# A message layer taken behind the sum: W_ih x W2 multiplied once on chip, first-layer units summed by destination

**Profile.** How to read it: one execution, slowest core, us unless ns; L and a number is a source line. 1 busy time by engine, 2 the same in 40 slices (tenths; PEclk the granted TensorE clock), 3 DMA queues, 4 the chain that set the end, 5 groups by cost and what they waited for, 6 DMA issues and landing times. The chain is left out here.

```text
span 1334.3 us, 22886 instructions
## 1 busy us (share of the span) xinstructions
PE 1297.0 (97%) x6420; PEld 1093.0 (82%) x6420; DVE 948.4 (71%) x2129; ACT 749.6 (56%) x1745; POOL 820.2 (61%) x1117
## 2 busy tenths in 40 slices
PE   6999999999899999999999999999999999999996
PEld 4778888888688888888888888888888888888884
DVE  5577444336577778777777877777778778777875
ACT  4522332203576666666666666666666666666652
POOL 4211241200677777777777777777777777777761
PEclk9999999999899999999999999999999999999997
DMA  8222543256533334343433333343433333333420
GB/s 328 77 79 89 195 164 133 95 208 222 189 127 123 138 126 134 118 137 123 134 125 128 132 125 134 126 134 119 140 119 134 125 130 130 127 133 126 134 95 32
DMA packets 62864, 179.58 MB, mean 135 GB/s; under 512 B 9328, under 2 KB 9968, under 8 KB 62704
## 3 DMA queue, kind: packets, MB, share of 16 engines
q1 hardware_dynamic: 46912, 99.20, 21.5%
q0 software_dynamic: 15920, 79.97, 17.7%
HBM read 141.86 MB, written 37.29 MB: 134 GB/s over the span
## 5 line engine op out<-in xcount | busy, mean ns | idle before, releaser
L1630 PE MATMUL bank<-whh_hi,x_hi 128*128 128x512 f32 x948 | 377.3, 398 | 6.1 <-DVE x L1576 6.1
L1630 PE MATMUL bank<-whh_hi,x_lo 128*128 128x512 f32 x948 | 370.5, 391 | 0.0
L1630 PE MATMUL bank<-whh_lo,x_hi 128*128 128x512 f32 x948 | 370.0, 390 | 0.0
L1630 PEld LDWEIGHTS bank<-whh_hi,x_hi 128*128 128x128 f32 x948 | 178.3, 188 | 42.1 <-DVE x L1576 6.6
L1630 PEld LDWEIGHTS bank<-whh_hi,x_lo 128*128 128x128 f32 x948 | 178.2, 188 | 38.4
L1630 PEld LDWEIGHTS bank<-whh_lo,x_hi 128*128 128x128 f32 x948 | 178.6, 188 | 34.7
L1449 POOL TENSOR_TENSOR h_n<-h,n_gate 128x512 f32<-128x512 f32 x79 | 102.2, 1293 | 66.8 <-ACT n_gate L1500 66.8
L1391 POOL TENSOR_TENSOR rstd<-var_eps,minus_half 128x1 f32<-128x1 f32 x158 | 88.8, 562 | 64.6 <-DVE var_eps L490 64.6
L1382 POOL DMA_INDIRECT gates<-gates_in,slot_at x79 | 85.2, 1079 | 50.3 <-issue 50.3
L1538 DVE TENSOR_TENSOR h_lo<-bank,h_hi 128x512 fp32r<-128x512 f32 x79 | 54.7, 692 | 80.6 <-ACT h_hi L1491 80.6
L1443 POOL TENSOR_TENSOR n_pre<-r_hn,gates 128x512 f32<-128x512 f32 x79 | 101.8, 1289 | 13.4 <-POOL r_hn L1439 13.2
(11 more groups left out here) (188 smaller groups left out, 3101.7 us busy)
## 6 DMA issues: line engine op xcount, KB each, us to landing
xt<-in_x SPq DMA_DIRECT2D x79, 256.0 KB, 2.8
x_lo_raw<-in_x_cols SPq DMA_DIRECT2D x79, 256.0 KB, 2.6
out<-y SPq DMA_DIRECT2D x79, 256.0 KB, 2.0
gates_in<-g_out SPq DMA_DIRECT2D x16, 768.0 KB, 3.4
wih_lo_raw<-in_wih_t SPq DMA_DIRECT2D x4, 768.0 KB, 14.8
whh_rows<-in_whh SPq DMA_DIRECT2D x4, 768.0 KB, 6.8
whh_lo_raw<-in_whh_t SPq DMA_DIRECT2D x4, 768.0 KB, 7.6
gates_in<-late_out SPq DMA_DIRECT2D x6, 256.0 KB, 6.8
```

What stands on the lines that cost most here:

```text
L1630: last = pe.matmul(to[0:R, :], a[:, s, k * R:(k + 1) * R], w[:, k, q * D:(q + 1) * D], start=n == 0, stop=n == 3 * DK - 1)
```

**Timings so far.**

| what | value |
|---|---|
| measured, median of 3 | 1336.02 us (1335.94 to 1336.04) |
| the profiled execution's own time | 1336.07 us |
| its span | 1334.3 us |
| TensorE matmul busy | 1297.0 us, 97%, 6420 matmuls |
| TensorE weight load busy | 1093.0 us, 82% |
| VectorE busy | 948.4 us, 71% |
| ScalarE busy | 749.6 us, 56% |
| GpSimd busy | 820.2 us, 61% |
| TensorE busy 0 to 20 us, 340 to 360 us | 7.34 us, 15.20 us of 20 |
| granted TensorE clock, 340 to 360 and 360 to 380 us | 0.94 and 0.89 |

**Computes.**

```python
h = layernorm(x)                                  # 10000 x 512
m_in = concatenate([h[src], edge_attr], axis=1)   # 2500 edges x 640
m = relu(m_in @ W1.T + b1) @ W2.T + b2            # 512 units, then 512
agg = segment_sum(m, dst, num_segments=10000)
gi = agg @ W_ih.T + b_ih                          # 10000 x 1536
gh = h @ W_hh.T + b_hh
i_r, i_z, i_n = split(gi, 3);  h_r, h_z, h_n = split(gh, 3)
r = sigmoid(i_r + h_r);  z = sigmoid(i_z + h_z);  n = tanh(i_n + r * h_n)
h_new = (1 - z) * n + z * h
x = x + h + gamma * (h_new - run_mean) * rsqrt(run_var + eps) + beta
x = x + moe_ffn(layernorm(x))                     # 8 experts, top 2, and a shared one
```

**Patch.** The message's second layer and W_ih are both linear and only a sum lies between them. The new kernel multiplies W_ih by W2 once on chip, in place of W_ih's high and low parts, and sums relu(first layer) by destination instead of the full message. The first layer now computes rows of edges (128 edges x 512 units for one tile) instead of columns, b1 is added by VectorE from a row, and relu lies in ScalarE's and VectorE's splits. b2 becomes a row `v_row` = W_ih b2, made by 36 matmuls; each gate bank gets `v_row` times the number `deg` of rows of its group (or half group) with the same destination by one more VectorE pass. Product banks go from two to four, the two extra output slots of the last group go, and the order of work changes on all engines.

```diff
--- before.py
+++ after.py
...
@@ -544,18 +546,24 @@
         return g + len(HALVES)
     def bank_of_rows(g, j):
-        return bank[2 + (j if g == 0 else j % 2)]
-
-
-    SUM_BANKS = (0, 1, 4, 5)
-    LAST_BANKS = (3, 4, 1, 5, 6, 7)
+        return bank[2 + (j if g < 2 else j % 2)]
+
+    LAST_BANKS = (0, 1, 4, 5, 6, 7)
+
+    def bank_of_sums(g, f):
+        return bank[(0, 1, 6, 7)[f] if g == 0 else f]
+
+    def bank_of_v(q):
+        return bank[4 + q]
+
+    def bank_of_fused(q, i):
+        return bank[4 * (q % 2) + i]
...
@@ -563,13 +571,13 @@
     def bank_of(c, q):
         if c < EC - SUP:
-            return bank[6 + (3 * c + q) % 2]
+            return bank[4 + (3 * c + q) % 4]
         return bank[LAST_BANKS[(3 * (c - EC + SUP) + q) % len(LAST_BANKS)]]
     def banks_of(c):
-        return 2 if c < EC - SUP else len(LAST_BANKS)
+        return 4 if c < EC - SUP else len(LAST_BANKS)
...
@@ -809,29 +818,27 @@
                                bank_of_rows(g, j)[:, 0:DK * R].rearrange("p (k r) -> p k r", k=DK),
                                ACT.Copy).then_inc(t_hi, 1)
-            def layer1(g, b):
-                act.wait_ge(l1, DK * g + b + 1)
-                wait_from(act, l2, SUP * g)
-                act.activation(r_raw[:, b, :], bank[b % 2][:, 0:SW], ACT.Relu, bias=b1_col[:, b:b + 1])\
-                    .then_inc(relu_done, 1)
-                act.wait_ge(relu_done, DK * g + b + 1)
-                hi_of(r_hi[:, b, :], r_raw[:, b, :]).then_inc(r_hi_done, 1)
-
             def messages_hi(g, j):
                 act.wait_ge(msg_done, SUP * g + j + 1)
                 wait_from(act, agg, DK * g)
-                hi_of(msg_hi[:, j, :], msg_raw[:, j, :]).then_inc(msg_hi_done, 1)
+                act.activation(msg_hi[:, j, :], msg_raw[:, j, :], ACT.Relu).then_inc(msg_hi_done, 1)
             def sums_hi(g, f):
                 act.wait_ge(agg, DK * g + f + 1)
                 wait_from(act, g_prod, 3 * SUP * g)
-                act.activation(a_hi[:, f, :], bank[SUM_BANKS[f]][:, 0:SW], ACT.Copy).then_inc(a_hi_done, 1)
+                act.activation(a_hi[:, f, :], bank_of_sums(g, f)[:, 0:SW], ACT.Copy).then_inc(a_hi_done, 1)
             def wih_hi_of(k):
                 act.wait_ge(wih_in[k], 16)
                 if k == DK - 1:
                     act.wait_ge(bias_done, 1)
                 hi_of(wih_hi[:, k, :], wih_raw[:, k, :]).then_inc(wih_hi_done, 1)
+
+            def fused_hi(q, i):
+
+                act.wait_ge(fused_prod, 3 + DK * (q + 1))
+                act.activation(wih_hi[:, i, q * D:(q + 1) * D], bank_of_fused(q, i)[:, :], ACT.Copy)\
+                    .then_inc(fused_hi_done, 1)
             for n, at in enumerate((slice(0, 3), slice(3, K1))):
                 act.wait_ge(w1_in[n], 16)
...
             def messages(g, j):
-                dve.wait_ge(l2, SUP * g + j + 1)
+                dve.wait_ge(l1, SUP * g + j + 1)
                 wait_from(dve, agg, DK * g)
-                dve.tensor_tensor(msg_raw[:, j, :], bank[j % 2][0:R, :], b2_row[:, :], ALU.add)\
+                dve.tensor_tensor(msg_raw[:, j, :], bank[j % 2][0:R, :], b1_row[:, :], ALU.add)\
                     .then_inc(msg_done, 1)
             def messages_lo(g, j):
                 dve.wait_ge(msg_hi_done, SUP * g + j + 1)
-                lo_of(msg_lo[:, j, :], msg_raw[:, j, :], msg_hi[:, j, :]).then_inc(msg_lo_done, 1)
-
-            def layer2(g):
-                messages(g, 0)
-                for j in range(1, SUP):
-                    messages(g, j)
-                    messages_lo(g, j - 1)
-                messages_lo(g, SUP - 1)
+                dve.scalar_tensor_tensor(msg_lo[:, j, :], msg_raw[:, j, :], 0.0, msg_hi[:, j, :].bitcast(F32),
+                                         ALU.max, ALU.subtract).then_inc(msg_lo_done, 1)
+
+            def fused_lo(q):
+                for i in range(DK):
+                    dve.wait_ge(fused_hi_done, 3 + DK * q + i + 1)
+                    at = slice(q * D, (q + 1) * D)
+                    dve.tensor_tensor(wih_lo[:, i, at], bank_of_fused(q, i)[:, :], wih_hi[:, i, at].bitcast(F32),
+                                      ALU.subtract).then_inc(fused_lo_done, 1)
             def sums_lo(g, of=slice(0, DK)):
                 for f in range(DK)[of]:
                     dve.wait_ge(a_hi_done, DK * g + f + 1)
-                    dve.tensor_tensor(a_lo[:, f, :], bank[SUM_BANKS[f]][:, 0:SW], a_hi[:, f, :].bitcast(F32),
+                    dve.tensor_tensor(a_lo[:, f, :], bank_of_sums(g, f)[:, 0:SW], a_hi[:, f, :].bitcast(F32),
                                       ALU.subtract).then_inc(a_lo_done, 1)
             def take_gates(c, q):
                 at = slice(q * D, (q + 1) * D)
+
+                if q == 0:
+                    dve.wait_ge(deg_done, c // SUP + 1)
+                    dve.wait_ge(fused_hi_done, 3)
+                dve.wait_ge(g_prod, 3 * c + q + 1)
+                dve.scalar_tensor_tensor(bank_of(c, q)[0:R, :], v_row[:, at], deg[:, c:c + 1], bank_of(c, q)[0:R, :],
+                                         ALU.mult, ALU.add).then_inc(g_deg, 1)
                 before = ig_bias[:, at]
                 if c >= SUP:
                     before = out_of(c)[:, at]
@@ -990,7 +1012,7 @@
                         dve.wait_ge(carried[slot_of(c)], 16 * carries(c))
                 elif q == 0 and c >= GS:
                     dve.wait_ge(g_stored[c % GS], 16 * (c // GS))
-                dve.wait_ge(g_prod, 3 * c + q + 1)
+                dve.wait_ge(g_deg, 3 * c + q + 1)
                 dve.tensor_tensor(out_of(c)[:, at], bank_of(c, q)[0:R, :], before, ALU.add).then_inc(g_added, 1)
...
             dve.tensor_copy(all_dst[:, E:E + EC], dst_f[:, 0:EC]).then_inc(all_dst_done, 1)
-            take_gates(0, 1)
             dve.wait_ge(all_dst_done, 2).then_inc(held["dve"], 1)
-            find(0)
-            take_gates(0, 2)
-            find(1)
-            attributes_lo(2)
-            for j in range(2):
-                transposed_lo(2, j)
-            take_gates(1, 0)
-            find(2)
-            take_gates(1, 1)
-            compare(1)
-            take_gates(1, 2)
-            find_before(0)
-            find_before(1)
-            layer2(1)
-            for j in range(2, SUP):
-                transposed_lo(2, j)
-            for c in range(2, SUP):
+            for n in range(GE):
+                find(n)
+            fused_lo(0)
+            for n in range(NSUB // 2):
+                find_before(n)
+            fused_lo(1)
+            for n in range(NSUB // 2, NSUB):
+                find_before(n)
+            fused_lo(2)
+            for q in range(3):
+                take_gates(0, q)
+            last_places()
+            for c in range(1, SUP):
+                for j in (2 * c - 2, 2 * c - 1):
+                    if j < SUP:
+                        transposed_lo(2, j)
                 for q in range(3):
                     take_gates(c, q)
-                    if 3 * (c - 2) + q + 2 < NSUB - 2:
-                        find_before(3 * (c - 2) + q + 2)
             sums_lo(1)
-            for n in range(NSUB - 2, NSUB):
-                find_before(n)
-            last_places()
             for g in range(2, NSUP):
+                messages(g, 0)
+                compare(g)
+                messages(g, 1)
+                messages_lo(g, 0)
+                messages_lo(g, 1)
                 if g + 1 < NSUP:
                     stats(g + 1)
-                for b in range(DK):
-                    layer1(g, b)
-                    if b == 1:
-                        compare(g)
-                for q in range(3):
-                    take_gates(SUP * (g - 1), q)
-                if g + 1 < NSUP:
-                    attributes_lo(g + 1)
-                    for j in range(2):
-                        transposed_lo(g + 1, j)
-                for q in range(3):
-                    take_gates(SUP * (g - 1) + 1, q)
-                layer2(g)
-                if g + 1 < NSUP:
-                    for j in range(2, SUP):
-                        transposed_lo(g + 1, j)
+                for j in range(2):
+                    for q in range(3):
+                        take_gates(SUP * (g - 1) + j, q)
+                messages(g, 2)
+                messages(g, 3)
+                messages_lo(g, 2)
+                messages_lo(g, 3)
                 for j in range(2, SUP):
+                    if g + 1 < NSUP:
+                        if j == 2:
+                            attributes_lo(g + 1)
+                        transposed_lo(g + 1, 2 * j - 4)
+                        transposed_lo(g + 1, 2 * j - 3)
                     for q in range(3):
                         take_gates(SUP * (g - 1) + j, q)
                 sums_lo(g)
...
@@ -1232,53 +1253,70 @@
                                         ident[0:R, 0:R])
                 last.then_inc(t_e, 1)
-            def layer1(g):
-                for b in range(DK):
```

(215 more changed lines are left out.)

76 lines of the change are left out of this document (30 added, 46 removed).

**Estimate beforehand.** TensorE was taken to set the pace of the edge stage, with the node stage untouched. From 1336.0 us, 13.6 us of net matmul time go and about 3.5 us come back: 1325.9 us, predicted as 1326, range 1320 to 1334.

**After the run.** The kernel needs nearly the same time, 0.37% less.

| what | before | after |
|---|---|---|
| measured, median of 6 runs each | 1336.18 us | 1331.45 us (1330.99 to 1331.86) |
| ratio | | 0.9963, 95% interval 0.9950 to 0.9976 |
| the profiled execution's own time | 1336.07 us | 1331.40 us |
| its span | 1334.3 us | 1329.6 us |
| TensorE matmul busy, matmuls | 1297.0 us, 6420 | 1286.3 us, 6360 |

A forecast was written before the change was run, and what follows sets the result against it.

The forecast's parts named there:

- the end of the edge stage: Last tiles take two passes each beside W_hh splits, ahead of the first gates gather: 1 to 2 us come back.
- three places where something comes back: Start, fused block and end of the edge stage, where VectorE's added work does not hide: together about +3.5 us.
- VectorE's work per group against TensorE's (35 us in 50): Edge groups: TensorE about 50 us, VectorE about 35, four banks to run ahead, so most added VectorE work hides.
- The price of a matmul: TensorE, edge stage: 0.227 us per 512-column matmul; 54.4 us go, 40.8 us come, net -13.6 us.
- The start: Layer two no longer covers the messages' split and the next group's normalising: 1 to 2 us come back.
- The passes in the other groups: Part of 60 added VectorE passes over gate banks, 41 us in all at 0.69 us each, expected mostly to hide.
- The fused block: Product of the two weights, where evictions alternate with index searches of 2.8 us: 0 to 2 us come back.
- The strongest rival of the prediction: VectorE falls 3 to 4 us behind TensorE in every group and at the last: 1341 us; chance of slower 0.09.

**Why the prediction was wrong in its size.**

**The main cause.** The change takes 60 matmuls from TensorE, 13.6 us, and 11.7 us of that had arrived when the last edge group began. Only 4.1 us were left at that group's last row addition, and 4.7 us in the measured time (1336.2 to 1331.4 us). Most of what is missing went into the second VectorE pass that each gate bank now needs: in the last group it lies on the chain addition, store, gather of carried rows, addition, store, gather of gates, on which the node stage starts. With these 12 passes left out the kernel took 1325.4 us, 6.1 us less than the new kernel; with 12 such passes put into the kernel before it took 6.2 us more (1342.7 us). Both ways much the same price. From VectorE's first bank of the last group to the end of its last addition it is 25.6 us in the kernel before, 33.1 in the new one and 26.5 in the new one without these passes: of 7.6 us lost there, 6.6 go with the passes, and all else that changed in that group accounts for 1.0.

**Which step failed.** The prediction was 1326 us, a gain of 10. It named the end of the edge stage as one of three places where something comes back, and priced it at 1 to 2 us, without counting the passes and waits that stand there in series. By the traces that term was 7.6 us (11.7 to 4.1): six passes and their gaps ahead of the carried gather took 4.9 us, five behind it 3.9 us (the first hides in the wait for the gather), one W_hh split that GpSimd held up 0.9 us, and a quicker store between the two halves gave 2.1 back. The error was to count VectorE's work per group against TensorE's (35 us in 50). In the last group VectorE also splits and centres W_hh, and in both kernels, between its first bank and its last addition there, it never waits for a product of TensorE, only for the gather (8.4 us before, 5.6 us after), so a comparison of busy shares says nothing of it. (A slip beside this: the middles of the three terms, 1.5, 1 and 1.5 us, add up to 4.0 and not to 3.5; it changes nothing.)

**What held.**
- The price of a matmul. 60 fewer at 0.227 us are 13.6 us, and 11.7 us arrived at the last group (12.5 us in a second profile of the new kernel).
- The start, priced at 1 to 2 us: 1.9 us are missing ahead of the last group (1.1 in the second profile). This is a remainder, not a measured loss: 0.3 us more waiting and some 1.2 us of matmuls at half pace are seen in the first profile, the rest is not placed. TensorE's waits ahead of the last group add up to hardly more than before (8.4 to 8.1 us, without the first 9.3 us of both), but two of them, 2.7 us each, stand close together. One is for the normalised rows, as the prediction said. It did not name the counting of rows by destination, a new reduction of 2.29 us on VectorE ahead of them; no run moves it. Another order of ScalarE's and VectorE's work there brought the kernel to 1328.1 us, 3.3 us less; so the start held more to win than it had lost.
- The passes in the other groups hide. With 48 of them left out the kernel took 1333.5 us, no less than the new kernel's 1330.9 to 1331.5. That it was slower isn't explained.
- The fused block costs TensorE no wait at all: the product of the weights has 0.0 us of idle time ahead of it, and so have the W_ih products. The prediction had allowed 0 to 2 us.

**The strongest rival of the prediction**, that VectorE falls behind TensorE by 3 to 4 us in every group and again at the last (1341 us), was right about the engine and the last group, wrong about the others.

The Trainium skill, *VectorE: DVE Perf Modes*, section "The TRN2 errata", states (N+151)/0.96 ns for a float32 `tensor_tensor` of N elements, 691 ns at 512. This case's trace agrees: 690 and 691 ns for the additions. The prediction priced the new pass at the same 0.69 us; with a row, a column and a bank it takes 748 ns here.

**What to carry to other kernels.**

When a change moves work from TensorE to VectorE, don't compare busy shares over a stage: find the last chain of the stage, count how often the moved work stands on it, and price that in series, with the waits between its links. A chain through a store and a gather is entered twice. Work on that chain that needs nothing from it (here the splits of W_hh, which lie between the additions on VectorE) is the first candidate to be put elsewhere; that wasn't tried. So is a pass that doesn't need what the chain waits for. The new pass adds b2's part to a bank and needs no carried row, yet only one of the last six stands ahead of the wait for the gather, and VectorE is idle for 5.6 us there (up to 328.25 us). TensorE's last product starts at 329.5 us and a bank takes 12 products of 0.227 us, 2.7 us, so four more banks were ready by then: some 3 us, an estimate from 4 passes of 0.75 us. That wasn't tried either.

**What the runs showed of the hardware.**

- **VectorE and GpSimd hold each other up.** A W_hh split takes 1.75 us alone and, in the new kernel, 2.68 us once, at 330.25 us, when GpSimd had begun an operation on 128x512 rows at 330.05 us. GpSimd's timeline in the new kernel:

```profile
330.05 1.27 POOL L1449 TENSOR_TENSOR x_h_b<-x_h,bn_shift 128x512 f32<-128x512 f32 x1 [3.47 <-ACT x_h L520]
331.28 2.07 POOL L1432 TENSOR_TENSOR rstd<-var_eps,minus_half 128x1 f32<-128x1 f32 x1
```

  330.05 + 1.27 is 331.3, and 1.75 us behind that is 333.1; the split ends at 332.9. The small operation of GpSimd behind it then takes 2.07 us where it takes 0.59 us at 325.32 us. Where VectorE came first, with the second passes of the last group left out (split at 327.89 for 1.75 us, GpSimd's row operation at 328.49), it is GpSimd's that takes 2.29 us. The Trainium skill, *SBUF — State Buffer*, section "SBUF: two separate sides", says that a VectorE operation with two SBUF inputs and a GpSimd operation that reads SBUF take a shared pair of ports exclusively, whoever starts first, for the whole instruction. The traces agree: in each case the later one takes about as much longer as the earlier one had left. The wait put 0.9 us into the last chain of the new kernel.
- **Half pace of TensorE behind short waits.** In the new kernel, after two waits of 2.7 us with 1.4 us of transposes between them, the transposes and matmuls up to 44.8 us run at the lower of the two clocks (1.2 GHz): starts 0.43 us apart, then 0.23. The seven starts from 42.25 to 44.81 us cost some 1.2 us more than at full clock (6 x 0.2 us). In a second profile of the same kernel, behind waits of 2.7 and 2.2 us, this pace ends at 43.3 us.
- **A store that is ready earlier need not land earlier.** The same six 256 KB stores took 6.0 us in the median in the new kernel and 7.3 us with the second passes of the last group left out, with 2.1 MB of loads issued just ahead on the same queue at the same time in both; of 4.8 us won ahead of the stores, 1.6 us were left behind them.
